# Weighting gathered expert rows by eight scaled copies on ScalarE instead of one multiply on VectorE

### What does this kernel compute?

```python
comb = (ts1[..., :, None] + ts2[..., None, :]).reshape(N, NUM_HEADS, kc * kc)
fs, tci = jax.lax.top_k(comb, TOP_K)                       # TOP_K = 8
probs = jax.nn.softmax(fs, axis=-1)
eidx = i1 * NUM_SUB + i2
H_all = _gelu(latents @ W1)                                # 4096 x 128
hg = H_all[eidx]                                           # gathered rows
act = _gelu(jnp.einsum('nhkf,nf->nhk', hg, x_proj)) * probs
acc = jnp.einsum('nhk,nhkf->nf', act, hg)                  # weighted sum of rows
out = acc @ Wv / NUM_HEADS
```

### What was edited?

For batches 1 to 7 a unit's weighting is split into three pieces with places of their own. VectorE forms the eight weights per token; ScalarE multiplies each of the eight rows in place by its weight, one activation per row with a scale per partition; VectorE adds the eight rows in three steps, about 4.3 places behind the weights, once ScalarE is done. Batch 0 keeps the old form. All other pieces keep their places.

```diff
 DVE_AT = {
-    ("dot", 0, 15): 3.5, ("mult", -1, 0): 5.2, ("weigh", 0, 15): 7.5, ("mult", -1, 1): 11, ("mult", -1, 2): 14.6,
...
+    ("dot", 0, 15): 3.5, ("mult", -1, 0): 5.2, ("w", 0, 15): 7.5, ("mult", -1, 1): 11, ("adds", 0, 15): 11.8,
...
 ACT_AT = {
...
+    ("silu", -1, 0): 2, ("gelu", 0, 15): 5, ("silu", -1, 1): 5.5, ("scale", 0, 15): 7.9, ("silu", -1, 2): 10.7,
...
-KEY_WORK = ("dot", "gelu", "weigh", "accT", "keys", "addk", "proj")
+KEY_WORK = ("dot", "gelu", "w", "scale", "adds", "accT", "keys", "addk", "proj")
...
+            def scale(kb, u):
+                act.wait_ge(weighted, UNITS2 * (kb - 1) + u + 1)
+                for k in range(TOP):
+                    r = rows[:, ROW_SLOT[u], k, :]
+                    ins = nc.scalar.activation(r, r, ACT.Copy, scale=dots[:, u % 2, k:k + 1])
+                ins.then_inc(scaled, 1)
...
+            def weight(kb, u):
+                n = u % 2
+                dve.wait_ge(gelued, UNITS2 * kb + u + 1)
+                nc.vector.tensor_tensor(dots[:, n, :], acts[:, n, :], prob[:, u, :], ALU.mult).then_inc(weighted, 1)
+
+            def adds(kb, u):
+                r, done = rows[:, ROW_SLOT[u]], UNITS2 * (kb - 1) + u
+                dve.wait_ge(scaled, done + 1)
+                nc.vector.tensor_tensor(r[:, 0:4], r[:, 0:4], r[:, 4:8], ALU.add).then_inc(summed_rows, 1)
+                dve.wait_ge(summed_rows, 2 * done + 1)
+                nc.vector.tensor_tensor(r[:, 0:2], r[:, 0:2], r[:, 2:4], ALU.add).then_inc(summed_rows, 1)
+                if u % KEY_HEADS == 0 and u:
+                    wait_made(dve, ("accT", kb, u // KEY_HEADS - 1))
+                dve.wait_ge(summed_rows, 2 * done + 2)
+                nc.vector.tensor_tensor(acc[:, u % KEY_HEADS, :], r[:, 0, :], r[:, 1, :], ALU.add).then_inc(used, 1)
...
-                    elif kind == "weigh":
-                        weigh(m, n[0])
+                    elif kind == "w":
+                        weight(m, n[0])
+                    elif kind == "adds":
+                        adds(m, n[0])
```

More of the change, by code:

```diff
@@ L979 @@
-    ("weigh", 1, 12): 162, ("lists", 2, 3, 1): 164, ("mult", -1, 18): 167.4, ("dot", 1, 13): 168.5,
-    ("weigh", 1, 13): 173, ("dot", 1, 14): 178.5, ("weigh", 1, 14): 182}
-ACT_AT = {
[L982 to L998, removed]
-    ("hidden", -1, 9): 135.8, ("silu", -1, 14): 137.5, ("rows", -1, 11): 139.5, ("gelu", 1, 11): 140.2,
[L1000 to L1005, removed]
@@ new lines @@
+    ("dot", 0, 15): 3.5, ("mult", -1, 0): 5.2, ("w", 0, 15): 7.5, ("mult", -1, 1): 11, ("adds", 0, 15): 11.8,
+    ("mult", -1, 2): 14.6, ("dot", 1, 0): 15, ("addk", 0, 3): 16, ("stats", 0, 0): 16.5, ("w", 1, 0): 19,
+    ("mult", -1, 3): 20.5, ("normed", 0, 0): 21.5, ("adds", 1, 0): 23.3, ("shared_in", -1): 24, ("results", -2): 25,
+    ("mult", -1, 4): 26.6, ("choose", 1, 1, 0): 28, ("choose", 1, 1, 1): 30, ("mult", -1, 5): 32.2,
+    ("choose", 1, 1, 2): 33, ("dot", 1, 1): 36, ("logits", 0, 0): 37.8, ("choose", 1, 1, 3): 38.5,
@@ new lines @@
+    ("choose", 1, 1, 4): 40, ("mult", -1, 6): 41.4, ("w", 1, 1): 42, ("choose", 1, 1, 5): 44.9, ("logits", 0, 1): 45.2,
+    ("adds", 1, 1): 46.3, ("dot", 1, 2): 46.5, ("choose", 1, 1, 6): 48, ("logits", 0, 2): 48.8, ("w", 1, 2): 51,
+    ("mult", -1, 7): 54.2, ("choose", 1, 1, 7): 55, ("adds", 1, 2): 55.3, ("dot", 1, 3): 56.5, ("logits", 0, 3): 58.2,
+    ("w", 1, 3): 60, ("logits", 0, 4): 61.8, ("adds", 1, 3): 64.3, ("dot", 1, 4): 66, ("mult", -1, 8): 67.4,
+    ("w", 1, 4): 70.5, ("logits", 0, 5): 72, ("addk", 1, 0): 74.5, ("adds", 1, 4): 74.8, ("lists", 2, 0, 0): 75.2,
@@ new lines @@
+    ("logits", 0, 6): 76.6, ("dot", 1, 5): 77, ("w", 1, 5): 80.5, ("mult", -1, 9): 82.4, ("adds", 1, 5): 84.8,
+    ("lists", 2, 0, 1): 85.2, ("logits", 0, 7): 87, ("dot", 1, 6): 87.5, ("w", 1, 6): 91, ("update", 0): 92,
+    ("stats", 0, 1): 93, ("adds", 1, 6): 95.3, ("addv", 1, 0): 95.8, ("addv", 1, 1): 97, ("dot", 1, 7): 98,
+    ("lists", 2, 1, 0): 99, ("normed", 0, 1): 100.5, ("w", 1, 7): 101.5, ("mult", -1, 10): 102.2,
+    ("lists", 2, 1, 1): 105, ("adds", 1, 7): 105.8, ("dot", 1, 8): 107.5, ("mult", -1, 11): 110.8, ("w", 1, 8): 112,
@@ new lines @@
+    ("addk", 1, 1): 113, ("route", 0): 113.4, ("choose", 2, 0, 0): 115.5, ("choose", 2, 0, 1): 116,
+    ("adds", 1, 8): 116.3, ("choose", 2, 0, 2): 117.5, ("dot", 1, 9): 120, ("mult", -1, 12): 122, ("w", 1, 9): 123,
+    ("places", 0): 125.5, ("addv", 1, 2): 127, ("adds", 1, 9): 127.3, ("addv", 1, 3): 128.5, ("dot", 1, 10): 129,
+    ("choose", 2, 0, 3): 131, ("choose", 2, 0, 4): 132, ("mult", -1, 13): 132.8, ("choose", 2, 0, 5): 133,
+    ("w", 1, 10): 134, ("lists", 2, 2, 0): 136, ("adds", 1, 10): 138.3, ("dot", 1, 11): 138.5, ("mult", -1, 14): 139.8,
@@ new lines @@
+    ("choose", 2, 0, 6): 140.5, ("w", 1, 11): 142, ("lists", 2, 2, 1): 144, ("adds", 1, 11): 146.3,
+    ("mult", -1, 15): 146.4, ("choose", 2, 0, 7): 150.4, ("lists", 2, 3, 0): 150.5, ("addk", 1, 2): 153,
+    ("mult", -1, 16): 154.5, ("dot", 1, 12): 158, ("mult", -1, 17): 160.4, ("w", 1, 12): 162, ("lists", 2, 3, 1): 164,
+    ("adds", 1, 12): 166.3, ("mult", -1, 18): 167.4, ("dot", 1, 13): 168.5, ("w", 1, 13): 173, ("adds", 1, 13): 177.3,
+    ("dot", 1, 14): 178.5, ("w", 1, 14): 182, ("adds", 1, 14): 186.3}
@@ new lines @@
+ACT_AT = {
+    ("silu", -1, 0): 2, ("gelu", 0, 15): 5, ("silu", -1, 1): 5.5, ("scale", 0, 15): 7.9, ("silu", -1, 2): 10.7,
+    ("accT", 0, 3): 13.1, ("gelu", 1, 0): 16.8, ("silu", -1, 3): 17.2, ("scale", 1, 0): 19.4, ("rows", -1, 0): 20.8,
+    ("silu", -1, 4): 24.4, ("rows", -1, 1): 26.5, ("xT", 0, 0, 0): 27, ("xT", 0, 0, 1): 28, ("hidden", -1, 0): 28.8,
+    ("silu", -1, 5): 30.3, ("rows", -1, 2): 32.2, ("q", 0, 0): 34, ("out", -1, 0): 34.5, ("q", 0, 1): 35.7,
+    ("exp", 1, 1): 36.5, ("gelu", 1, 1): 38, ("hidden", -1, 1): 38.5, ("silu", -1, 6): 40, ("rows", -1, 3): 42,
+    ("scale", 1, 1): 42.4, ("out", -1, 1): 44, ("queries", 2, 0): 45, ("gelu", 1, 2): 48.2, ("hidden", -1, 2): 51,
+    ("scale", 1, 2): 51.4, ("silu", -1, 7): 52.7, ("rows", -1, 4): 54.7, ("queries", 2, 1): 55, ("out", -1, 2): 56.5,
+    ("gelu", 1, 3): 58.3, ("scale", 1, 3): 60.4, ("hidden", -1, 3): 63.8, ("silu", -1, 8): 65.5, ("rows", -1, 5): 67.5,
+    ("gelu", 1, 4): 68, ("out", -1, 3): 69.3, ("accT", 1, 0): 70, ("scale", 1, 4): 70.9, ("gelu", 1, 5): 78.6,
+    ("hidden", -1, 4): 78.8, ("silu", -1, 9): 80.5, ("scale", 1, 5): 80.9, ("rows", -1, 6): 82.5, ("out", -1, 4): 84.2,
+    ("gelu", 1, 6): 89.2, ("attended", 0): 90.2, ("scale", 1, 6): 91.4, ("k", 1, 0, 0): 91.9, ("queries", 2, 2): 92.5,
+    ("k", 1, 1, 0): 93.6, ("reluv", 1, 0): 97, ("reluv", 1, 1): 98, ("hidden", -1, 5): 98.4, ("gelu", 1, 7): 99.7,
+    ("silu", -1, 10): 100.1, ("scale", 1, 7): 101.9, ("rows", -1, 7): 102.1, ("out", -1, 5): 104,
+    ("xT", 0, 1, 0): 105.6, ("xT", 0, 1, 1): 106.5, ("hidden", -1, 6): 106.9, ("accT", 1, 1): 107.1,
+    ("silu", -1, 11): 108.6, ("gelu", 1, 8): 109.2, ("rows", -1, 8): 110.6, ("queries", 2, 3): 111,
+    ("out", -1, 6): 112.3, ("scale", 1, 8): 112.4, ("k", 1, 0, 1): 115, ("sigmoid", 0): 115.9, ("k", 1, 1, 1): 116.8,
+    ("hidden", -1, 7): 118.2, ("silu", -1, 12): 119.9, ("gate", 0, 0): 120.8, ("rows", -1, 9): 121.9,
+    ("gelu", 1, 9): 122, ("exp", 2, 0): 122.5, ("scale", 1, 9): 123.4, ("out", -1, 7): 123.6, ("gate", 0, 1): 125,
+    ("reluv", 1, 2): 128.3, ("hidden", -1, 8): 129, ("reluv", 1, 3): 129.8, ("silu", -1, 13): 130.7,
+    ("gelu", 1, 10): 131, ("rows", -1, 10): 132.7, ("out", -1, 8): 134.4, ("scale", 1, 10): 134.43,
+    ("hidden", -1, 9): 135.8, ("silu", -1, 14): 137.5, ("rows", -1, 11): 139.5, ("gelu", 1, 11): 140.2,
+    ("out", -1, 9): 141.2, ("scale", 1, 11): 142.4, ("hidden", -1, 10): 142.6, ("silu", -1, 15): 144.3,
+    ("rows", -1, 12): 146.3, ("out", -1, 10): 148, ("accT", 1, 2): 148.9, ("hidden", -1, 11): 150.8,
+    ("silu", -1, 16): 152.5, ("rows", -1, 13): 154.5, ("out", -1, 11): 156.2, ("hidden", -1, 12): 156.6,
+    ("silu", -1, 17): 158.3, ("gelu", 1, 12): 159.7, ("rows", -1, 14): 160.3, ("out", -1, 12): 162,
+    ("scale", 1, 12): 162.4, ("hidden", -1, 13): 163.6, ("silu", -1, 18): 165.3, ("out", -1, 13): 169,
+    ("hidden", -1, 14): 169.6, ("gelu", 1, 13): 170.2, ("out", -1, 14): 171.5, ("scale", 1, 13): 173.4,
+    ("gelu", 1, 14): 180.2, ("scale", 1, 14): 182.4}
@@ L1138, in keys_and_layer1 @@
         weighed = sem("rows_weighed")
+        weighted, scaled, summed_rows = sem("weights_known"), sem("rows_scaled"), sem("weighted_rows_added")
         dotted, gelued = sem("rows_dotted"), sem("dots_gelued")
@@ L1472, in _ @@
                         gelu(m, n[0])
+                    elif kind == "scale":
+                        scale(m, n[0])
                     elif kind == "queries":
```

### What does the profiler show before the change?

One profiled execution on the slowest core, in us unless ns is written; L12 is line 12 of the kernel. 1 busy time (PEld: TensorE's weight loads), 2 busy tenths in 40 slices (PEclk: granted clock), 3 DMA queues, 4 the chain that ended last, 5 costly groups with the idle time before them and its releaser, 6 DMA issues. The chain is left out here.

```text
span 4037.5 us, 43398 instructions
## 1 busy us (share of the span) xinstructions
PE 3437.2 (85%) x11808; PEld 1589.1 (39%) x11808; DVE 2515.1 (62%) x6360; ACT 1457.3 (36%) x2134; POOL 2380.3 (59%) x1758
## 2 busy tenths in 40 slices
PE   7999999999999999999753164978897988989897
PEld 2232232323323232232431042545554555545554
DVE  3857848587584866847467466666676675765221
ACT  3434434334333434434221012443434343435132
POOL 5647656475664647656137477767676767677110
PEclk9999999999999999999786577999999998999999
DMA  3001010010101001010249564538453757465211
GB/s 101 21 21 36 13 43 21 27 27 16 43 16 38 21 16 38 16 27 21 90 115 162 109 70 58 106 78 109 74 110 77 109 80 106 79 101 87 61 55 50
DMA packets 145660, 247.18 MB, mean 61 GB/s; under 512 B 32400, under 2 KB 90832, under 8 KB 144080
## 3 DMA queue, kind: packets, MB, share of 16 engines
q0 software_dynamic: 41216, 96.54, 19.4%
q1 hardware_dynamic: 104064, 147.75, 12.4%
q10 hardware_dynamic: 144, 0.00, 0.0%
HBM read 165.79 MB, written 44.83 MB: 52 GB/s over the span
## 5 line engine op out<-in xcount | busy, mean ns | idle before, releaser
L1327 POOL DMA_INDIRECT s_rows<-hidden_table,s_expert_at x1024 | 1037.3, 1013 | 417.1 <-issue 397.0
L496 DVE TENSOR_SCALAR s_probs<-ps_scores 128x1024 f32<-128x1024 f32 x512 | 617.0, 1214 | 428.2 <-PE ps_scores L615 381.5
L375 ACT ACTIVATE s_probs<-s_probs 128x1024 f32<-128x1024 f32 x512 | 541.4, 1057 | 883.6 <-DVE s_probs L496 881.8
L615 PE MATMUL ps_scores<-s_query,s_krope 64*128 64x512 f32 x2048 | 588.3, 653 | 48.3 <-DVE s_probs L496 38.0
L629 PE MATMUL ps_av<-s_probs,s_v 128*64 128x512 f32 x2048 | 556.9, 625 | 1.3 <-ACT s_probs L375 0.5
L280 POOL TENSOR_TENSOR s_pool_prob_sum<-s_pool_prob_sum,s_probs 128x1024 f32<-128x1024 f32 x192 | 453.2, 2360 | 66.0 <-ACT s_probs L375 51.3
L259 POOL TENSOR_TENSOR s_krope<-s_kraw,s_cosT 128x1024 f32<-128x1024 f32 x64 | 150.6, 2352 | 404.6 <-ACT s_kraw L354 404.6
L615 PEld LDWEIGHTS ps_scores<-s_query,s_krope 64*128 64x128 f32 x2048 | 157.3, 187 | 472.6 <-issue 285.1
L1604 DVE CUSTOM_DVE_ANT_0 s_found<-s_rows,s_proj 128x128 f32<-128x128 f32 x1024 | 229.1, 288 | 160.7 <-DMA s_rows<-hidden_table,s_expert_at 141.0
L1770 DVE TENSOR_TENSOR s_hid<-s_hid,s_ps_b 128x512 f32<-128x512 f32 x136 | 93.3, 686 | 325.7 <-PE s_ps_b L1939 280.6
L478 DVE RECIPROCAL s_recip<-s_recip 128x128 f32<-128x128 f32 x256 | 238.4, 939 | 60.4 <-ACT s_recip L352 60.3
(11 more groups left out here) (207 smaller groups left out, 5051.8 us busy)
## 6 DMA issues: line engine op xcount, KB each, us to landing
s_kswap<-s_kraw SPq DMA_DIRECT2D x256, 128.0 KB, 2.3
s_rows<-hidden_table,s_expert_at POOLq DMA_INDIRECT x1024
s_mask_or_rows<-in_maskT SPq DMA_DIRECT2D x64, 256.0 KB, 5.2
s_xs<-expert_slots SPq DMA_DIRECT2D x120, 128.0 KB, 2.5
expert_results<-s_y SPq DMA_DIRECT2D x120, 128.0 KB, 1.9
s_context<-in_ctx POOLq DMA_DIRECT2D x8, 1024.0 KB, 5.2
s_x<-x_after_attention SPq DMA_DIRECT2D x16, 512.0 KB, 8.1
s_ctxT<-in_ctxT SPq DMA_DIRECT2D x16, 512.0 KB, 5.9
```

Of the source, the lines that this page charges most:

```text
L375: nc.scalar.activation(p, p, ACT.Exp, scale=SCALE).then_inc(exp_done, 1)
L496: nc.vector.tensor_scalar(probs[:, i % PROB_SLOTS, :], ps_s[i % SCORE_SLOTS][:], CLIP / SCALE, -CLIP / SCALE, ALU.min, ALU.max).then_inc(c ...
L615: ins = nc.tensor.matmul(ps_s[i % SCORE_SLOTS][:, a * SEQ:(a + 1) * SEQ], krope[head, t % K_SLOTS, kt * P:(kt + 1) * P], query[head, t % 2 ...
L1327: nc.gpsimd.indirect_dma_start(out=rows[:, slot, k, :], out_offset=None, in_=d["table"], in_offset=bass.IndirectOffsetOnAxis(ap=expert_at[ ...
```

### What were the times without the change?

| what | before |
|---|---|
| median of 3 runs | 4024.9 us (4024.74 to 4026.02) |
| profiled execution | 4039.14 us, span 4037.5 us |
| busy, share of the span | PE 85%, DVE 62%, POOL 59%, ACT 36% |
| 3000 to 3200 us, busy of 200 us | PE 172.16, DVE 136.92, ACT 86.25, POOL 144.21 |
| row gathers between 2400 and 3800 us | 828, of 1015 ns each (128 per batch) |

### Faster or slower?

Run time stayed within half a per cent, up by 0.32%.

The changed kernel takes 4035.86 us (median of 20 runs, 4026.41 to 4049.2) against 4024.82 us of the kernel before (20 runs, 4010.04 to 4036.2): a ratio of 1.0032, 95% interval 1.0022 to 1.0042. It is slower by 11 us between the two medians and by 13 us by the ratio (9 to 17).

A forecast was written before the change was run, and what follows sets the result against it. The prediction saw no engine full, with the last-ending chain changing between TensorE's tiles, row gathers and VectorE's queue; -33 + 16 + 42 = +25 us gave 4050 us, between 3985 and 4105.

The forecast's parts named there:

- VectorE's relief: Multiply of 1227 ns per unit leaves VectorE; 5 us of it on the chain per 200 us, at most 33 us gained.
- ScalarE's queue: Copies stand ahead of SiLU and evictions on ScalarE; a third of 16 units delays one, 6 us per batch, 42 us lost.
- rows that come free later: A unit's rows come free some 2.3 us later, lost where gathers wait for a slot: 16 us in all.
- The copies' size: Eight scaled 128x128 copies per unit on ScalarE: 0.40 us each, 3.2 us per unit, 51 us per batch.
- The way to the other side: Copies fall into ScalarE's idle time, slots have slack, VectorE's shorter queue helps TensorE: about 3985 us; chance of faster 0.27.

### Why it came out slower, and what the prediction had right

The main cause: moving the multiply off VectorE was worth 38 us, but ScalarE's copies, as a load in its queue and as a new wait for VectorE, took back more, some 51 us. With neither the multiply nor the copies done, the kernel took 0.9905 of the time before (0.9882 to 0.9928). With the copies put back as a mere load on ScalarE, into a buffer that nobody reads, and the additions at their places in the change, it took 0.9969 (0.9956 to 0.9981): about 26 us lost (15 to 36). With the copies made to the rows and waited for, which is the change, it took 1.0032: another 25 us lost (19 to 32). The sum, -38 + 26 + 25 = +13 us, is the measured ratio by construction, since each part is the difference between two of these kernels.

**The direction and the time.** Predicted were +25 us, 4050 us, within 3985 to 4105; measured are +11 us by the medians, +13 by the ratio, 4035.86 us. The prediction added up three terms: -33 us for VectorE's relief, +42 for ScalarE's queue, +16 for rows that come free later. The first two had the mechanism right, the third only in part. That the sum came within 12 us is partly luck: measured by the kernels above, the terms were off by 5, 16 and 9 us, and not all in the same direction.

**The relief of VectorE.** The prediction read 5 us of multiplies in 200 us of chain and put the gain at 33 us at most; over seven batches of 216 us the 5 us are 38 us, from which it took some 5 us off for the wait that comes instead. The run without multiply and copies gave 38 us (29 to 47), so the pieces on the chain came near, though read from a single stretch. The 137 us of VectorE's busy time that were removed (112 units of 1.227 us) were worth little more than a quarter of it. One part was not seen: gathers on GpSimd are held up while VectorE multiplies. One that began at 3028.97 us, during a multiply of 1.23 us that began at 3028.60, took 1.67 us, and the one ahead of it 0.95 us. Of the 77 gathers between 2400 and 3800 us that began while a multiply ran, 76 took the rest of that multiply and another 0.80 to 0.86 us; the 65 under way when a multiply began took 0.96 us in the mean:

```profile
3027.72 0.95 POOL L1327 DMA_INDIRECT s_rows<-hidden_table,s_expert_at  x1 [0.31 <-issue]
...
3028.60 1.23 DVE L1616 TENSOR_TENSOR s_rows<-s_rows,s_dots 128x1024 f32<-128x1024 f32 x1
...
3028.97 1.67 POOL L1327 DMA_INDIRECT s_rows<-hidden_table,s_expert_at  x1 [0.30 <-issue]
```

In the change the mean gather between 2400 and 3800 us is 978 instead of 1015 ns, which is 4.7 us of GpSimd per batch of 128 gathers. How much of the 38 us is due to it no run here takes apart. The Trainium skill, "SBUF — State Buffer", section "SBUF: two separate sides", says that VectorE and GpSimd share a port pair as an exclusive lock, also when VectorE has two inputs in SBUF and GpSimd reads SBUF, and that whichever starts first blocks the other for its whole instruction. The trace agrees for the gather that starts second; a multiply that starts second was not held up, with 1.225 us in the mean where a gather was under way and 1.232 us elsewhere.

**The copies' size.** The prediction estimated 0.40 us each and 3.2 us per unit from a neighbour of 486 ns with two operands per partition. Eight of them took 2.44 us: 389 ns each, started about 0.29 us apart. The size was put too high by a third. The Trainium skill, "ScalarE: Activation LUTs", section "What ACT_TABLE_LOAD costs", gives 186 ns plus 0.833 ns per element of a row, about 93 ns more per operand that is read per partition, and about 93 ns of overlap from one to the next. Worked out from these figures for 128 elements and one such operand, the estimate is 386 ns each and 2.44 us for eight, and the trace agrees.

**ScalarE in order.** The prediction said that copies standing ahead of SiLU and evictions would delay TensorE's tiles, and put this at 42 us, with a third of the units delaying something by a little over 1 us, a guess that no row had given. With the copies as a load the loss was about 26 us beside the relieved VectorE, the additions' later places included, and 12 us (ratio 1.0031) with all weighting kept on VectorE. That the load delays the SiLU is seen in the waits between 2400 and 3800 us: TensorE waits for it 52.5 us without multiply and copies, 97.9 us with the load, and 121.7 us in the change, and VectorE's product 6.0, 62.5 and 56.4 us. So the mechanism was right and the term too large. How much of the 26 us is the load's and how much the later places' stays open: the gathers, too, waited 99 us with the load and 29 us without (2300 to 3760 us).

**The hand-over.** The prediction took the rows to come free 2.3 us later and priced this at 16 us, through the gathers alone. They did come free later, by 3.0 us in the mean (the last addition begins 5.7 instead of 2.7 us after the weights), but that lateness is mostly the additions' place in VectorE's order and not the wait for the copies: it is 5.0 us where no addition waits for a copy, and 5.3 us where VectorE keeps the multiply. In the ninth unit of most batches it is 11.4 us in all three. What the wait for the copies itself adds costs about 25 us, so the term was too small, and its form was wrong. Where VectorE reaches the additions early, it stands still for the copies: 74.1 us between 2400 and 3800 us. That stretch holds 6.4 batches (817 gathers, 128 per batch), so it is 11.6 us per batch of the 19.6 us that the multiply had cost. The gathers' waits between 2300 and 3760 us rose as well, from 99 us with the load to 123 us in the change, and the one on the chain before, of 6.85 us, is 10.42 us after, behind an addition that had waited 3.15 us for its copies. The prediction had said in half a sentence that VectorE would meet this wait, but gave it no price of its own.

**Which half of the hand-over.** It isn't the later place alone: with the multiply kept on VectorE and the additions at their later places the kernel took 0.9987 of the time before. With the copies, pulling up two units' additions made it slower still (1.0068; VectorE's wait rose to 99.1 us), and putting all additions four places later cost more than that (1.0227; VectorE's wait fell to 15.1 us, but TensorE's wait for the sums rose from 21.4 to 69.3 us). So both sides of the hand-over cost time, and the change's places lie between the two. How the 25 us divide between VectorE's standing still and the late slots stays open, as does what the later place costs when the multiply is gone. One more thing was not taken apart. TensorE's granted clock, a mean over stretches at full and at half clock, moved with some of these times: over the runs it was 0.928 before, 0.929 in the change and 0.930 with the load, but 0.932 with neither multiply nor copies and 0.923 with all additions four places later. A part of the prices of these last two may lie there; the change against the kernel before is hardly touched.

**The way to the other side.** The prediction's case for about 3985 us was that the copies fall into ScalarE's idle time and that the relief stays. The relief alone, with neither multiply nor copies, came to 3990.9 us; only the idle time isn't free, since ScalarE was busy for 86.25 of 200 us and the load cost time nonetheless.

### What carries over to other kernels?

An engine that is idle half of the time has no spare half if it takes its work in order and others wait for its results: look at who waits for the work that stands behind the new piece, not at the busy share. Work moved to another engine brings two new waits, for the hand-over and for the hand-back, and the place of the hand-back in the first engine's order is a trade between standing still and late release. When parts push in opposite directions, price each one by a kernel that has it alone; the busy time removed (137 us here) says little, and its part on the chain (38 us, read from one stretch) came near what was measured.

### What did the runs show of the hardware?

Eight scaled copies of 128x128 on ScalarE take 2.44 us, 0.305 us each, although one alone lasts 389 ns. A gather issued by GpSimd that began during a VectorE multiply of two SBUF operands took 1.67 us, where the one ahead of it took 0.95. Of 77 gathers that began during such a multiply, 76 ended 0.80 to 0.86 us after the multiply did, while a multiply that began during a gather took no longer than others (1.225 against 1.232 us). Leaving that multiply out brought the mean gather from 1015 to 980 ns.
